# A chunked gated delta rule: the work of one step written in another order on four engines

## The chip, the cores and the metric

The kernel runs on one core of one Trainium2 chip. The metric is the device time of one execution, in microseconds (us). The engines are TensorE (PE in the rows; PEld is its weight load), VectorE (DVE), ScalarE (ACT), GpSimd (POOL) and SyncE (SP), which issues the transfers. Each runs its own program in order, and they meet through semaphores.

## The reference, cut to what matters

The whole is a two-layer model: a gated delta-rule layer with a gated mixture behind it, then attention with a second mixture. The change touches the delta rule alone, which for two batches, 16 key heads, 2 value heads to each, and chunks of tokens computes:

```python
G = cumsum(g);  diff = G[..., :, None] - G[..., None, :]
M = where(strict, b * exp(diff) * (k @ k.T), 0)
A = where(incl, scale * exp(diff) * (q @ k.T), 0)
Tinv = solve_triangular(I + M, I, lower=True)
u0 = Tinv @ (b * v);  w = Tinv @ (b * exp(G) * k)
# step by step over the chunks of a head:
u = u0 - w @ S
o = A @ u + qd @ S
S = exp(gC) * S + kd.T @ u
```

Ahead of it stand the projection of the inputs to q, k, v and z, a causal convolution of four taps and SiLU; behind it a normalisation of `o`, a gate `silu(z)` and the output projection.

## The kernel before

`delta_phase` walks 128 steps (`STEPS`): 16 key heads times 8 chunks of 128 tokens. A step holds 2 batches and 2 value heads, so four matrices of 128 x 128 (`M`), which lie side by side as 512 columns of one PSUM bank (`bank[0]` to `bank[7]`) or one SBUF tile. Every engine runs the same loop `turns`, whose `body(i, p, live)` is written out by hand as a list of calls. Iteration i works at once on step i, on step i - 1 and on step i - 2; `p` is the parity of i and `q` that of i - 1. Outside the loop four iterations at either end are written out. There is no planner: the order of calls in the four `body` functions is the order of the work.

The inverse of I + M is grown from 2 x 2 blocks to 32 x 32 in four levels, l = 1 to 4. A level is a loop over three engines:

- TensorE: `turn_blocks(l - 1)` transposes the inverse so far (`r_first` or `r_cmp`) into `bank[6]`, and `level_block(l)` multiplies it (`r_blk`) with `m_cmp`.
- VectorE: `blocks_t` copies the transpose to `t_cmp`, and `join_block(l)` writes the product under a mask into `z_neg`.
- TensorE: `grow_block(l)` multiplies `t_cmp` and `z_neg` into `bank[7]`.
- ScalarE: `grown_compact(l)` copies that to `r_cmp`, for the next transpose, and `grown_blocks(l)` copies it in four pieces to `r_blk` (at level 4 to `r_inv`), for the next level.

Ahead of level 1 stand `mix` (VectorE, the masked and decayed `m_neg`), `compact_m` (ScalarE, `m_cmp`), `first_level` (VectorE, `r_first`) and `expand_first` (ScalarE, `r_blk`). Behind level 4 stand `level_pair`, `join_pair`, `grow_pair`, `grown_pair` (64 x 64), then `turn_level_half`, `turned_half`, `copy_half`, `grow_half`, `grown_half` (128 x 128). `updates` gives u, `state_update` and `states` the next state, `attend` and `outputs` the output `o`.

Between these hops TensorE does the large independent products: `project_a` and `project_b` (512 columns), `project_z`, `keys_state`, `queries_state`, `keys_keys`, `project_output` (256 columns).

`o` then goes through GpSimd and ScalarE: `gate_outputs` (GpSimd, `gated`, 512 columns), `gated_sums` (ScalarE, four squares with sums), `output_norms` and `scale_outputs` (GpSimd, `scaled`, 512 columns), `turn_output` (TensorE). The third GpSimd operation of 512 columns is `row_differences` (`decay`), which `distances` on ScalarE waits for. `scales` on GpSimd makes the small factors that `mix` needs, out of `square_sums` on ScalarE.

The transfers are issued by SyncE alone (`chunk`, `weights`, `weights_z`, `weights_out`, `load_taps`), in program order, each behind the waits written ahead of it. The change does not touch them.

Of the kernel before, what the change touches and what calls it, by code (L numbers as in the profile page):

```python
# [351 lines left out]
def delta_phase(nc, A, sh, sem):  # L352

    with ExitStack() as ctx:
# [179 lines left out]
        def _(pe):  # L534
# [9 lines left out]
            def project_a(i, p):  # L544

                need(pe, dve_rhs, i)
                if isinstance(i, int) and i == 0:
                    pe.wait_ge(act_ra, 2)
                project(pair(i, p), 2 * p, pe_pa)

            def project_b(i, p):

                need(pe, dve_qs, i)
                if isinstance(i, int) and i == 0:
                    pe.wait_ge(act_rb, 2)
                project(pair(i, p), 2 * p + 1, pe_pb)
# [13 lines left out]
            def keys_keys(n, pn):  # L570

                need(pe, dve_o, n - 1)
# [13 lines left out]
            def queries_state(n, pn):  # L586

                need(pe, act_rb, n + 3, STEPS)
# [17 lines left out]
            def turn_v(n, pn):  # L606

                pe.wait_ge(dve_sv, n + 1)
                need(pe, dve_y, n)
# [4 lines left out]
            def turn_blocks(l, n):  # L614

                if l == 0:
                    pe.wait_ge(dve_r0, n + 1)
                    need(pe, dve_t, TURNS * n)
                else:
                    pe.wait_ge(act_rc, GROWN * n + l)  # L620
                    pe.wait_ge(dve_z, GROWN * n + l)
                pe.transpose(bank[6][:, P:2 * P], (r_first if l == 0 else r_cmp)[:], ident).then_inc(pe_tr, 1)  # L622

            def level_block(l, n):
# [4 lines left out]
                pe.wait_ge(dve_t, TURNS * n + l)  # L629
# [4 lines left out]
            def grow_block(l, n):  # L634
# [3 lines left out]
                if l == 1:  # L638
                    need(pe, act_rh, n)
# [50 lines left out]
            def updates(n):  # L690
# [3 lines left out]
                pe.wait_ge(act_vb, n + 1)  # L694
# [4 lines left out]
            def state_update(n, pn):  # L699

                pe.wait_ge(act_ue, n + 1)
# [5 lines left out]
            def attend(n, pn):  # L707
# [3 lines left out]
                need(pe, dve_kqk, n + 2, STEPS)  # L711
# [38 lines left out]
            def body(i, p, live):  # L750
                q = 1 - p
                if live(1):
                    turn_blocks(2, i - 1)
                if live(0):
                    keys_tokens(i, p)
                if live(1):
                    level_block(3, i - 1)
                    keys_state(i - 1, q)
# [11 lines left out]
                if live(1):  # L770
                    turn_blocks(4, i - 1)
                    level_pair(i - 1, q)
                if live(0):
                    project_z(i, p, 1)
                if live(1):
                    grow_pair(i - 1)
                if live(p - 2):
                    project_a(i, p)
                if live(1):
                    turn_level_half(i - 1, q)  # L780
                if live(p - 2):
                    project_b(i, p)
                if live(0):
                    turn_blocks(0, i)
                if live(1):
                    grow_half(i - 1)
                if live(0):
# [24 lines left out]
        def _(act):  # L812
# [28 lines left out]
            def square_sums(n):  # L841

                need(act, pl_rn, 2 * n - 1)
# [1445 lines left out]
```

## Time and profile before

| | us |
|---|---|
| median of 3 runs | 4473.76 |
| lowest and highest | 4470.61, 4477.01 |
| the profiled execution, its own time | 4474.5 |
| its span, first to last instruction | 4472.5 |

The delta stage fills the span from about 130 us to 3035 us. A profile lists instructions by engine with their start, their length and, in square brackets, how long the engine sat idle before them and what released it. Instructions of one line that follow each other are merged into one row ("x4"). On TensorE the difference between the starts of two rows is what a group really costs there, since matmuls overlap at their ends.

### The profile page before, as it was taken

Reading aid. Unit: us, or ns where it says so; the run is one execution under the profiler, and the core shown is the slowest. Engines: PE = TensorE matmul, PEld = TensorE weight load, DVE = VectorE, ACT = ScalarE, POOL = GpSimd, SP = SyncE. Lnnn points to the kernel's source line nnn. Section 1 sums busy time; section 2 is a strip of 40 time slices with the busy share of each in tenths; the row PEclk is TensorE's granted clock in tenths of the full one; section 3 lists DMA queues with packets and bytes.
Section 4 is the critical chain, followed back from the end, with each engine's and each line's share of the span. In section 5 each row is a group of like instructions: output and inputs, shape, how many; then the busy total and the mean of one; then the engine's idle time right before and its main releaser. Section 6 shows DMA issues by size and latency. Waiting matters only on the chain. (4 is left out here: it accounts for less than half of the span.)

```text
span 4472.5 us, 98729 instructions
## 1 busy us (share of the span) xinstructions
PE 4001.9 (89%) x29300; PEld 2257.7 (50%) x29300; DVE 3340.3 (75%) x7312; ACT 3006.7 (67%) x9812; POOL 1000.7 (22%) x1600
## 2 busy tenths in 40 slices
PE   4799999999999999999999999985579999997999
PEld 4455555555555555555555555554413232232445
DVE  5788888888888888888888888865688888883333
ACT  0588888888888888888888888871137677774211
POOL 1133333333333333333333333321100000000221
PEclk7899999999999999999999999997779999998999
DMA  2110101100101001001010011100010000001000
GB/s 74 37 34 24 34 29 29 33 29 29 33 24 33 29 29 33 29 29 33 24 33 29 29 33 29 29 15 20 18 30 17 20 15 15 15 15 44 5 5 10
DMA packets 146517, 120.05 MB, mean 27 GB/s; under 512 B 55873, under 2 KB 122945, under 8 KB 146002
## 3 DMA queue, kind: packets, MB, share of 16 engines
q1 hardware_dynamic: 146386, 118.45, 9.4%
q8 instruction: 65, 1.06, 0.1%
q14 instruction: 66, 0.54, 0.0%
HBM read 74.45 MB, written 6.29 MB: 18 GB/s over the span
## 5 line engine op out<-in xcount | busy, mean ns | idle before, releaser
L1788 ACT ACTIVATE probs<-s_ps 128x512 f32<-128x512 f32 x1024 | 556.5, 598 | 277.2 <-PE s_ps L1722 271.2
L1860 DVE TENSOR_REDUCE row_max<-m_ps 128x1 f32<-128x1024 f32 x512 | 607.4, 1216 | 101.4 <-PE m_ps L1711 101.4
L1242 POOL TENSOR_TENSOR gated<-o,z_silu 128x512 f32<-128x512 f32 x128 | 210.4, 1644 | 1697.1 <-DVE o L1118 1683.0
L1011 DVE SCALAR_TENSOR_TENSOR conv<-raw,taps,conv 128x512 f32<-128x512 f32 x768 | 549.2, 742 | 0.0
L540 PE MATMUL bank<-h_res,w_qkv 128*128 (+1 forms) x1024 | 509.5, 621 | 8.9 <-DMA w_qkv<-in_L_attn_W_qkvz 8.9
L1067 DVE COPY_PREDICATED z_neg<-block_masks_sb,bank 128x512 f32<-128x512 int32 x512 | 373.9, 730 | 127.1 <-PE bank L631 109.2
L1062 DVE COPY t_cmp<-bank 128x128 f32<-128x128 f32 x640 | 184.7, 289 | 361.1 <-PE bank L622 360.7
L891 ACT ACTIVATE r_blk<-bank 32x128 f32<-32x128 f32 x1536 | 406.1, 264 | 13.6
L1722 PE MATMUL s_ps<-q_rows,k_rows 99*128 99x512 bf16 x1024 | 316.0, 385 | 25.7 <-DVE attended L1820 11.7
L1711 PE MATMUL m_ps<-k_rows,q_rows 96*128 96x512 bf16 x1024 | 286.5, 396 | 42.2 <-DMA k_rows<-ones_row 30.3
L736 PE MATMUL bank<-w_out,o_t 128*128 (+1 forms) x1024 | 289.8, 406 | 12.4 <-ACT o_t L940 0.8
L601 PE MATMUL bank<-w_z,h_in 128*128 128x256 f32 x1024 | 289.7, 406 | 0.0
L925 ACT ACTIVATE u_end<-bank,gate_end 128x128 f32<-128x128 f32 x512 | 146.4, 369 | 201.2 <-PE bank L696 201.2
L1738 PE MATMUL pv_ps<-probs,v_unit 128*32 128x512 f32 x2048 | 275.4, 610 | 1.1 <-ACT probs L1788 0.7
L1722 PEld LDWEIGHTS s_ps<-q_rows,k_rows 99*128 99x128 bf16 x1024 | 98.6, 97 | 349.2 <-ACT probs L1788 225.3
L631 PE MATMUL bank<-r_blk,m_cmp 128*32 128x128 f32 x4096 | 218.7, 283 | 55.9 <-DVE t_cmp L1062 45.0
L641 PE MATMUL bank<-z_neg,t_cmp 128*32 128x128 f32 x4096 | 219.0, 286 | 48.6 <-DVE z_neg L1067 47.4
L540 PEld LDWEIGHTS bank<-h_res,w_qkv 128*128 128x128 f32 x1024 | 175.0, 190 | 168.7 <-issue 160.2
L878 ACT ACTIVATE r_blk<-r_first 32x128 f32<-32x128 f32 x512 | 157.4, 307 | 102.3 <-DVE r_first L1057 97.8
L736 PEld LDWEIGHTS bank<-w_out,o_t 128*128 128x128 f32 x1024 | 174.7, 190 | 84.5 <-issue 68.8
L601 PEld LDWEIGHTS bank<-w_z,h_in 128*128 128x128 f32 x1024 | 174.7, 190 | 44.8 <-issue 25.6
L641 PEld LDWEIGHTS bank<-z_neg,t_cmp 128*32 128x32 f32 x4096 | 81.4, 108 | 201.1 <-DVE z_neg L1067 187.4
(263 smaller groups left out, 8521.1 us busy)
## 6 DMA issues: line engine op xcount, KB each, us to landing
h_in<-h_res SPq DMA_DIRECT2D x128, 256.0 KB, 2.6
decay<-gate_sums SPq DMA_DIRECT2D x128, 256.0 KB, 3.4
q_rows<-qk_rows SPq DMA_DIRECT2D x288, 32.0 KB
w_qkv<-in_L_attn_W_qkvz SPq DMA_DIRECT2D x16, 512.0 KB, 3.8
w_z<-in_L_attn_W_qkvz SPq DMA_DIRECT2D x16, 256.0 KB, 2.9
w_out<-in_L_attn_W_out SPq DMA_DIRECT2D x16, 256.0 KB, 3.1
wmod<-in_L_wmod SPq DMA_DIRECT2D x2, 1536.0 KB, 8.2
qk_rows<-qk_parts SPq DMA_DIRECT2D x16, 192.0 KB, 2.2
```

Source lines behind the costliest of these rows:

```text
L540: mm = pe.matmul(bank[ct % 2][:], w_qkv[:, k, ct * P:(ct + 1) * P], sh.h[:, k, bass.ds(c0 * (B * P), 2 * B * P)], start=(k == 0), stop=(k ...
L601: mm = pe.matmul(bank[2][:, b * 256:(b + 1) * 256], h_in[pn][:, k, b, :], w_z[:, k, :], start=(k == 0), stop=(k == KT - 1))
L641: mm = pe.matmul(bank[7][SB * b:SB * (b + 1), 0:P], t_cmp[:, SB * b:SB * (b + 1)], z_neg[l][:, b * P:(b + 1) * P], start=True, stop=True)
L736: mm = pe.matmul(bank[3][:, b * 256:(b + 1) * 256], o_t[:, b * RATIO + r, :], w_out[:, bass.ds(kh % 2, 1), r * DIM:(r + 1) * DIM].rearrang ...
L891: ins = act.activation(dst[rows, :, rows], head_cols(bank[7][rows, 0:P]), ACT.Copy)
L1011: dve.scalar_tensor_tensor(conv[j][:, a], src, w, conv[j][:, a], ALU.mult, ALU.add).then_inc(dve_conv, 1)
L1067: dve.copy_predicated(z_neg[l][:].rearrange("p (b m c) -> p b m c", b=NB, m=M), sh.block_masks[:, l - 1].rearrange("p (m c) -> p m c", m=M ...
L1711: mm = pe.matmul(m_ps[t % 2][:, hf * 512:(hf + 1) * 512], q_rows[p][0:DATA, hq, h, qt * P:(qt + 1) * P], k_rows[p][0:DATA, hf * 512:(hf + ...
L1722: pe.matmul(ring(u, p, ("s", slot, h))[:], k_rows[p1][:, kc * P:(kc + 1) * P], q_rows[p1][:, hq, h, :], start=True, stop=True).then_inc(mm ...
L1738: mm = pe.matmul(pv_ps[32 * h:32 * h + 32, :], v_unit[buf][:, kc, :], probs[slot % 2][:, h, :], start=(kc == 0), stop=(kc == KC - 1))
L1788: act.activation(probs[slot % 2][:, h, :], ring(u, p, ("s", slot, h))[:], ACT.Exp, scale=float(HD) ** -0.5).then_inc(exp, 1)
L1860: dve.tensor_reduce(row_max[hq][:, t % 16:t % 16 + 1], m_ps[t % 2][:], AX.X, ALU.max).then_inc(red, 1)
```

## The change

The same operations run in another order on TensorE, ScalarE, VectorE and GpSimd. The borders of an iteration are moved: level 3 of step i is now finished on TensorE at the end of iteration i, and the squares of `gated` are summed at the end of iteration i on ScalarE. In time, GpSimd's order becomes: `scales` of a step, `gate_outputs`, `row_differences`, `output_norms`, `scale_outputs`. Before, it was `scales`, `gate_outputs`, `output_norms`, `row_differences`, `scale_outputs`. Waits that the new order makes needless are dropped from TensorE's functions, and some are added. The diff, cut to what changes:

```diff
 def project_a(i, p):
-    need(pe, dve_rhs, i)
-    if isinstance(i, int) and i == 0:
-        pe.wait_ge(act_ra, 2)
 def project_b(i, p):
-    need(pe, dve_qs, i)
-    if isinstance(i, int) and i == 0:
-        pe.wait_ge(act_rb, 2)
 def keys_tokens(n, pn):
-    need(pe, dve_s, n - 1)
 def keys_keys(n, pn):
-    need(pe, dve_o, n - 1)
+    pe.wait_ge(dve_sq, n + 1)
 def keys_state(n, pn):
-    need(pe, act_ra, n + 3, STEPS)
 def queries_state(n, pn):
-    need(pe, act_rb, n + 3, STEPS)
+    need(pe, dve_s, n)
 def project_z(n, pn, b):
-        need(pe, act_xt, n - 2)
 def turn_v(n, pn):
-    need(pe, dve_y, n)
 def turn_blocks(l, n):
-        need(pe, dve_t, TURNS * n)
-        pe.wait_ge(dve_z, GROWN * n + l)
 def level_block(l, n):
-    pe.wait_ge(dve_t, TURNS * n + l)
 def grow_block(l, n):
-    if l == 1:
-        need(pe, act_rh, n)
 def level_pair(n, pn):
-    need(pe, act_k, n + 2, STEPS)
-    need(pe, act_sq, n + 2, STEPS)
 def updates(n):
-    pe.wait_ge(act_vb, n + 1)
 def state_update(n, pn):
+    pe.wait_ge(act_k, n + 1)
 def attend(n, pn):
-    need(pe, dve_kqk, n + 2, STEPS)
 def turn_output(n):
-    need(pe, dve_zs, n + 3, STEPS)
 def project_output(n, b):
-        need(pe, act_u, n + 2, STEPS)
-        need(pe, act_ue, n + 2, STEPS)
...
 def body(i, p, live):
     q = 1 - p
-    if live(1):
-        turn_blocks(2, i - 1)
     if live(0):
         keys_tokens(i, p)
     if live(1):
-        level_block(3, i - 1)
+        turn_blocks(3, i - 1)
+        queries_state(i - 1, q)
+        need(pe, dve_t, TURNS * (i - 1) + 4)
+        level_block(4, i - 1)
+    if live(0):
+        keys_keys(i, p)
+    if live(1):
+        grow_block(4, i - 1)
+    if live(0):
+        project_z(i, p, 0)
+    if live(1):
+        turn_blocks(4, i - 1)
+        turn_v(i - 1, q)
+        level_pair(i - 1, q)
+    if live(p - 2):
+        need(pe, dve_qs, i - 1 + 1)
+        project_b(i, p)
+    if live(1):
+        grow_pair(i - 1)
         keys_state(i - 1, q)
-        grow_block(3, i - 1)
-        queries_state(i - 1, q)
-        turn_blocks(3, i - 1)
-        turn_v(i - 1, q)
-        level_block(4, i - 1)
-    if live(0):
-        keys_keys(i, p)
-    if live(1):
-        grow_block(4, i - 1)
-    if live(0):
-        project_z(i, p, 0)
-    if live(1):
-        turn_blocks(4, i - 1)
-        level_pair(i - 1, q)
-    if live(0):
+        turn_level_half(i - 1, q)
+    if live(0):
+        turn_blocks(0, i)
         project_z(i, p, 1)
-    if live(1):
-        grow_pair(i - 1)
+        need(pe, dve_t, TURNS * (i) + 1)
+        level_block(1, i)
+    if live(1):
+        grow_half(i - 1)
     if live(p - 2):
+        need(pe, dve_rhs, i - 1 + 1)
         project_a(i, p)
-    if live(1):
-        turn_level_half(i - 1, q)
-    if live(p - 2):
-        project_b(i, p)
-    if live(0):
-        turn_blocks(0, i)
-    if live(1):
-        grow_half(i - 1)
-    if live(0):
-        level_block(1, i)
+    if live(0):
+        need(pe, act_rh, i - 1 + 1)
+        grow_block(1, i)
     if live(1):
         updates(i - 1)
     if live(0):
-        grow_block(1, i)
+        turn_blocks(1, i)
     if live(2):
+        need(pe, dve_zs, i + 1, STEPS)
         turn_output(i - 2)
+    if live(0):
+        need(pe, dve_t, TURNS * (i) + 2)
+        level_block(2, i)
+    if live(1):
+        attend(i - 1, q)
+    if live(0):
+        grow_block(2, i)
     if live(1):
         state_update(i - 1, q)
     if live(0):
-        turn_blocks(1, i)
-    if live(1):
-        attend(i - 1, q)
-    if live(0):
-        level_block(2, i)
+        turn_blocks(2, i)
     if live(2):
         project_output(i - 2, 0)
     if live(0):
-        grow_block(2, i)
+        need(pe, dve_t, TURNS * (i) + 3)
+        level_block(3, i)
     if live(2):
         project_output(i - 2, 1)
+    if live(0):
+        grow_block(3, i)
 turns(pe, body)
 @block.scalar
 def square_sums(n):
+    act.wait_ge(pe_kt, n + 1)
 def grown_blocks(l, n):
+    act.wait_ge(pe_inv, GROWN * n + l)
...
 def body(i, p, live):
     q = 1 - p
-    if live(1):
-        grown_compact(2, i - 1)
-        grown_blocks(2, i - 1)
-    if live(0):
-        key_rows(i, p)
-    if live(2):
-        gated_sums(i - 2)
+    if live(0):
+        distances(i, p)
     if live(1):
         grown_compact(3, i - 1)
         grown_blocks(3, i - 1)
     if live(0):
         square_sums(i)
-    if live(1):
-        value_rows(i - 1, q)
+        key_rows(i, p)
+        decays(i, p)
+    if live(1):
         grown_compact(4, i - 1)
         grown_blocks(4, i - 1)
-    if live(0):
-        distances(i, p)
-        decays(i, p)
+        value_rows(i - 1, q)
+    if live(0):
+        compact_m(i, p)
     if live(1):
         grown_pair(i - 1)
     if live(0):
+        expand_first(i)
+    if live(1):
+        turned_half(i - 1)
+    if live(0):
         gates_tanh(i)
-        compact_m(i, p)
-    if live(1):
-        turned_half(i - 1)
-    if live(0):
-        expand_first(i)
     if live(1):
         grown_half(i - 1)
-        update_ends(i - 1, q)
-        update_rows(i - 1)
+    if live(-p):
+        conv_tanh(1 - p, 8 * i + 16)
     if live(0):
         grown_compact(1, i)
         grown_blocks(1, i)
+    if live(1):
+        update_rows(i - 1)
+        update_ends(i - 1, q)
     if live(2):
         output_rows(i - 2)
-    if live(-p):
-        conv_tanh(1 - p, 8 * i + 16)
+    if live(0):
+        grown_compact(2, i)
+    if live(p - 2):
+        raw_copy(pair(i, p), 2 * p, pe_pa, i + 3, act_ra)
+    if live(0):
+        grown_blocks(2, i)
     if live(p - 2):
         raw_copy(pair(i, p), 2 * p + 1, pe_pb, i + 3, act_rb)
-        raw_copy(pair(i, p), 2 * p, pe_pa, i + 3, act_ra)
+    if live(1):
+        gated_sums(i - 1)
 turns(act, body)
 @block.vector
...
     def conv_ops(*ops):
         if convolving:
+            if 0 in ops:
+                need(dve, dve_sq, i + 1)
+                need(dve, dve_sv, i)
             for n in ops:
                 convolve(i + p, 1 - p, 8 * i + 8, i + 2, n)
     conv_ops(0)
     if live(1):
+        blocks_t(3, i - 1)
+    conv_ops(1)
+    if live(1):
+        join_block(4, i - 1)
+    conv_ops(2)
+    if live(1):
+        query_rows(i - 1, q)
+    if live(0):
+        key_products(i)
+    if live(1):
+        blocks_t(4, i - 1)
+    if live(0):
+        mix(i, p)
+    if live(1):
+        join_pair(i - 1)
+    conv_ops(3, 4)
+    if live(0):
+        first_level(i)
+    conv_ops(5)
+    if live(1):
+        copy_half(i - 1)
+    if live(0):
+        blocks_t(0, i)
+    if live(1):
         residues(i - 1, q)
-        blocks_t(4, i - 1)
-    if live(0):
-        key_products(i)
-    if live(1):
-        join_pair(i - 1)
-    conv_ops(1)
-    if live(0):
-        mix(i, p)
-    conv_ops(2, 3)
-    if live(0):
+    conv_ops(6, 7)
+    if live(0):
+        join_block(1, i)
+        gates_silu(i, p)
         weights_t(i, p)
-        first_level(i)
-    conv_ops(4)
-    if live(1):
-        copy_half(i - 1)
-    if live(0):
-        gates_silu(i, p)
-        blocks_t(0, i)
-    conv_ops(5, 6)
-    if live(0):
-        join_block(1, i)
-    conv_ops(7)
-    if live(0):
-        blocks_t(1, i)
-    if live(1):
-        states(i - 1, q)
-    if live(0):
-        join_block(2, i)
-    if live(1):
-        outputs(i - 1, q)
     if live(-1):
         silu_keys(i + 1, q)
     if live(0):
+        blocks_t(1, i)
+        join_block(2, i)
+        silu_values(i, p)
+    if live(1):
+        outputs(i - 1, q)
+    if live(0):
         blocks_t(2, i)
+    if live(1):
+        states(i - 1, q)
+    if live(0):
         join_block(3, i)
-        silu_values(i, p)
     if live(2):
         add_output(i - 2)
-    if live(0):
-        blocks_t(3, i)
-        query_rows(i, p)
-        join_block(4, i)
 turns(dve, body)
 dve.wait_ge(dve_y, STEPS + 1)
...
     pool.tensor_tensor(scaled[:], gated[:], o_rnorm[:].unsqueeze(2).to_broadcast([P, M, P]), ALU.mult).then_inc(pl_x, 1)
     pool.wait_ge(pl_x, n + 1)
-row_differences(0, 0)
 def body(i, p, live):
     q = 1 - p
+    if live(1):
+        scales(i - 1, q)
     if live(2):
+        gate_outputs(i - 2, p)
+    if live(0):
+        row_differences(i, p)
+    if live(2):
+        output_norms(i - 2)
         scale_outputs(i - 2)
-    if live(0):
-        scales(i, p)
-    if live(1):
-        gate_outputs(i - 1, q)
-        output_norms(i - 1)
-    if live(-1):
-        row_differences(i + 1, q)
 turns(pool, body)
```

## Rows read from the trace of the kernel before

**Rows 1.** The page's head: span of the profiled execution.
```profile
span 4472.5 us, 98729 instructions
```

**Rows 2.** Busy time by stretch: us, busy (count) by engine, granted clock, DMA share, GB/s.
```profile
1000.00:1500.00 500.00, 471.64 (x4061) 293.70 (x4060) 409.96 (x970) 406.89 (x1475) 154.39 (x249) 1.00 0.10 29
```

**Rows 3.** One line's instructions: ns min/median/max, first and last start.
```profile
L1242 POOL TENSOR_TENSOR gated<-o,z_silu x128: 1263/1649/1660, 190.9 to 3022.6; 128x512 f32<-128x512 f32 x128
```

**Rows 4.** Timeline of TensorE: start, length, engine, line, operation, [idle before].
```profile
1520.83 0.27 PE L622 MATMUL bank<-masks_sb,r_first 128*128 128x128 f32 x1
1521.14 0.45 PE L686 MATMUL bank<-z_half,t_half 64*64 64x64 f32 x8
1521.93 0.42 PE L631 MATMUL bank<-r_blk,m_cmp 128*32 128x128 f32 x8 [0.35 <-DVE t_cmp L1062]
...
1523.80 0.43 PE L641 MATMUL bank<-z_neg,t_cmp 128*32 128x128 f32 x8 [0.35 <-DVE z_neg L1067]
...
1530.51 0.42 PE L631 MATMUL bank<-r_blk,m_cmp 128*32 128x128 f32 x8
1530.86 1.13 PE L582 MATMUL bank<-state,qkv 128*128 128x256 f32 x4
1531.92 0.43 PE L641 MATMUL bank<-z_neg,t_cmp 128*32 128x128 f32 x8
1532.28 1.13 PE L590 MATMUL bank<-state,qkv 128*128 128x256 f32 x4
...
1536.74 0.27 PE L622 MATMUL bank<-masks_sb,r_cmp 128*128 128x128 f32 x1
1537.32 0.29 PE L654 MATMUL bank<-r_inv,m_neg 32*32 32x32 f32 x16 [0.31 <-ACT r_inv L891]
```

**Rows 5.** Timeline of VectorE, same columns.
```profile
1520.71 0.28 DVE L1082 COPY z_half<-bank 128x128 f32<-128x128 f32 x1
...
1521.70 1.40 DVE L1011 SCALAR_TENSOR_TENSOR conv<-raw,taps,conv 128x512 f32<-128x512 f32 x2
1523.03 0.71 DVE L1067 COPY_PREDICATED z_neg<-block_masks_sb,bank 128x512 f32<-128x512 int32 x1
...
1528.12 0.85 DVE L1118 SCALAR_TENSOR_TENSOR o<-bank,rnorm,qs 128x256 f32<-128x256 f32 x2
1528.89 0.68 DVE L1017 SCALAR_TENSOR_TENSOR qkv<-conv_tanh,conv 128x512 f32<-128x512 f32 x1
...
1538.74 1.13 DVE L1042 SCALAR_TENSOR_TENSOR m_neg<-decay,beta_r,kqk 128x128 f32<-128x128 f32 x4
```

**Rows 6.** Timeline of GpSimd at the same place.
```profile
1529.05 1.65 POOL L1242 TENSOR_TENSOR gated<-o,z_silu 128x512 f32<-128x512 f32 x1 [13.24 <-DVE o L1118]
...
1533.52 1.04 POOL L1216 TENSOR_TENSOR decay<-decay,gate_in 128x512 f32<-128x512 f32 x1
```

**Rows 7.** Timeline of ScalarE.
```profile
1532.42 0.28 ACT L884 ACTIVATE r_cmp<-bank 128x128 f32<-128x128 f32 x1 [0.31 <-PE bank L641]
1532.59 1.09 ACT L891 ACTIVATE r_blk<-bank 32x128 f32<-32x128 f32 x4
...
1537.20 0.63 ACT L829 ACTIVATE decay<-decay 128x512 f32<-128x512 f32 x1
```

**Rows 8.** Groups of instructions, 1500 to 1600 us: busy, mean ns.
```profile
L934 ACT ACTIVATE gated_sq<-gated 128x128 f32<-128x128 f32 x20 | 5.9, 297 | 0.0
```

**Rows 9.** Timelines of VectorE and GpSimd at the stage's ends.
```profile
152.52 1.02 POOL L1227 TENSOR_TENSOR rnorm<-rnorm,pw 128x4 f32<-128x4 f32 x1
153.00 0.48 DVE L1008 TENSOR_SCALAR conv<-raw,taps 128x512 f32<-128x512 f32 x1
...
154.23 1.92 DVE L1042 SCALAR_TENSOR_TENSOR m_neg<-decay,beta_r,kqk 128x128 f32<-128x128 f32 x4 [0.76 <-POOL beta_r L1233]
...
154.59 1.15 POOL L1216 TENSOR_TENSOR decay<-decay,gate_in 128x512 f32<-128x512 f32 x1
...
3002.97 1.27 POOL L1242 TENSOR_TENSOR gated<-o,z_silu 128x512 f32<-128x512 f32 x1 [13.74 <-DVE o L1118]
```

More of the change, by code:

```diff
@@ L756, in body @@
                 if live(1):
-                    level_block(3, i - 1)
-                    keys_state(i - 1, q)
-                    grow_block(3, i - 1)
+                    turn_blocks(3, i - 1)
                     queries_state(i - 1, q)
-                    turn_blocks(3, i - 1)
-                    turn_v(i - 1, q)
+                    need(pe, dve_t, TURNS * (i - 1) + 4)
                     level_block(4, i - 1)
@@ L771, in body @@
                     turn_blocks(4, i - 1)
+                    turn_v(i - 1, q)
                     level_pair(i - 1, q)
-                if live(0):
-                    project_z(i, p, 1)
+                if live(p - 2):
+                    need(pe, dve_qs, i - 1 + 1)
+                    project_b(i, p)
                 if live(1):
                     grow_pair(i - 1)
-                if live(p - 2):
-                    project_a(i, p)
-                if live(1):
+                    keys_state(i - 1, q)
                     turn_level_half(i - 1, q)
-                if live(p - 2):
-                    project_b(i, p)
                 if live(0):
                     turn_blocks(0, i)
+                    project_z(i, p, 1)
+                    need(pe, dve_t, TURNS * (i) + 1)
+                    level_block(1, i)
                 if live(1):
                     grow_half(i - 1)
+                if live(p - 2):
+                    need(pe, dve_rhs, i - 1 + 1)
+                    project_a(i, p)
                 if live(0):
-                    level_block(1, i)
+                    need(pe, act_rh, i - 1 + 1)
+                    grow_block(1, i)
                 if live(1):
@@ L973, in body @@
                 if live(0):
-                    gates_tanh(i)
-                    compact_m(i, p)
+                    expand_first(i)
                 if live(1):
@@ L978, in body @@
                 if live(0):
-                    expand_first(i)
+                    gates_tanh(i)
                 if live(1):
                     grown_half(i - 1)
-                    update_ends(i - 1, q)
-                    update_rows(i - 1)
+                if live(-p):
+                    conv_tanh(1 - p, 8 * i + 16)
                 if live(0):
@@ L986, in body @@
                     grown_blocks(1, i)
+                if live(1):
+                    update_rows(i - 1)
+                    update_ends(i - 1, q)
                 if live(2):
                     output_rows(i - 2)
-                if live(-p):
-                    conv_tanh(1 - p, 8 * i + 16)
+                if live(0):
+                    grown_compact(2, i)
+                if live(p - 2):
+                    raw_copy(pair(i, p), 2 * p, pe_pa, i + 3, act_ra)
+                if live(0):
+                    grown_blocks(2, i)
                 if live(p - 2):
                     raw_copy(pair(i, p), 2 * p + 1, pe_pb, i + 3, act_rb)
-                    raw_copy(pair(i, p), 2 * p, pe_pa, i + 3, act_ra)
+                if live(1):
+                    gated_sums(i - 1)
             turns(act, body)
@@ L1163, in body @@
                 if live(1):
-                    residues(i - 1, q)
-                    blocks_t(4, i - 1)
+                    blocks_t(3, i - 1)
[5 more added lines that the diff above has]
+                    query_rows(i - 1, q)
                 if live(0):
@@ L1180, in body @@
                 if live(0):
-                    gates_silu(i, p)
                     blocks_t(0, i)
-                conv_ops(5, 6)
+                if live(1):
+                    residues(i - 1, q)
+                conv_ops(6, 7)
                 if live(0):
                     join_block(1, i)
-                conv_ops(7)
+                    gates_silu(i, p)
+                    weights_t(i, p)
+                if live(-1):
+                    silu_keys(i + 1, q)
                 if live(0):
                     blocks_t(1, i)
+                    join_block(2, i)
[3 more added lines that the diff above has]
+                if live(0):
+                    blocks_t(2, i)
                 if live(1):
@@ L1191, in body @@
                 if live(0):
-                    join_block(2, i)
-                if live(1):
-                    outputs(i - 1, q)
-                if live(-1):
-                    silu_keys(i + 1, q)
-                if live(0):
-                    blocks_t(2, i)
                     join_block(3, i)
-                    silu_values(i, p)
                 if live(2):
                     add_output(i - 2)
-                if live(0):
-                    blocks_t(3, i)
-                    query_rows(i, p)
-                    join_block(4, i)
             turns(dve, body)
```

2 lines of the change are left out of this document (removed).

## The prediction

> **What bounds the kernel now.** I read the head of the page first, for the length that the sum is made against [rows 1]: the span is 4472.5 us, the profiled execution took 4474.5 us, 2.0 us more, and the median of the runs shown is 4473.76 us, 0.7 us less than that. Then the busy time by stretch [rows 2]: in the steady part of the delta stage TensorE is busy 471.64 us of 500 (94%), VectorE 82%, ScalarE 81%, GpSimd 31%, at a granted clock of 1.00, the upper of the two levels. So TensorE is the bound, and all that another order can remove is the time in which TensorE waits. Then one line that runs once in a step [rows 3]: from its first to its last start there are 127 steps, (3022.6 - 190.9) / 127 = 22.30 us each.
>
> Then TensorE's timeline over one step, to see where the 22.30 us hold waits [rows 4]. Four places do, and in each the reader should compare the distance between two starts with what the first group costs where nothing is in its way:
> - the transposes at 1520.83 and 1536.74: a transpose of 128 columns costs 0.11 us when more work follows at once (my reading of its neighbours in the same view). Here the next group starts 0.31 us later, as `grow_half` waits for `z_half`, which VectorE copies late [rows 5]: 0.20 us lost. At 1536.74 it is 0.58 us, as `level_pair` waits for `r_inv`: 0.47 us lost.
> - `level_block(1)` waits for `t_cmp`: 0.35 us.
> - `grow_block(1)` waits for `z_neg`: 0.35 us. Its `join_block` started at 1523.03 [rows 5], behind two convolution operations, though the product had been ready sooner.
>
> That is 1.37 us, so TensorE's own work in a step is 22.30 - 1.37 = 20.93 us. No order of the same work is faster than that. The ceiling on the gain is 126 steps x 1.37 = 173 us, which would give 4302 us.
>
> **What a level costs.** From `level_block` to `grow_block` it is 1.41 us (1530.51 to 1531.92), of which TensorE fills 0.35 with the product itself and 1.06 with one group of 256 columns. From `grow_block`'s start `r_cmp` begins 0.50 us later and takes 0.28, so the next transpose can start 0.9 to 1.0 us behind; `r_blk` is done at 1533.68, 1.76 us behind [rows 4, 7]. So each hop is covered if one group of 256 columns stands between product and growth, and about 1.5 us of groups between growth and next product, provided that VectorE and ScalarE take their part at once.
>
> **The new order, part by part.** I put t = 0 at the start of `grow_block(3)` and carry all four orders forward with start-to-start costs from the same views: a group of 256 columns 1.06 us, a projection of 512 columns about 1.9, a convolution operation 0.66, a 512-column operation of VectorE on a bank 0.60 to 0.66.
>
> `keys_tokens` (0.36), `turn_blocks(3)` (0.98, when `r_cmp` is just ready), `queries_state`, `level_block(4)` (2.15, `r_blk` ready at 1.8), `keys_keys`, `grow_block(4)` (3.56; `join_block(4)` runs 2.75 to 3.48). Then `project_z`, the transpose, `turn_v`, `level_pair` at 5.61: `r_inv` is ready at 5.4, so 0.47 us of wait goes. `project_b` covers `join_pair` (done at 7.0), `grow_pair` 7.75, `keys_state`, `turn_level_half` 9.15. Its `grown_pair` stands on ScalarE behind `value_rows` and `compact_m`, which end at 8.05, and is done at 8.8: covered by 0.3. `turn_blocks(0)` 9.55, `project_z`, `level_block(1)` 10.72: `t_cmp` is ready at 10.2, and `expand_first` ends at 10.3: 0.35 us goes. `grow_half` 11.07 finds `z_half` copied at 9.9: 0.20 us goes. `project_a` 11.52 needs `residues`, which end at 11.2. `grow_block(1)` 13.44: `join_block(1)` stands behind two convolution operations again, but now ends at 13.2, since 2.7 us of TensorE's work lie in between: 0.35 us goes.
>
> `updates` 13.80, transpose, `turn_output`, `level_block(2)` 15.71, `attend` 16.06, `grow_block(2)` wanted at 17.05: `join_block(2)` starts at 16.31 and its result is ready at 17.12. So there is a new wait of 0.07 us. `state_update`, transpose, `project_output`, `level_block(3)` 19.6, `project_output`, and `grow_block(3)` of the next step at 21.03. Nothing is covered by less than 0.1 us on this way except `level_block(2)`, which finds `t_cmp` ready at 15.70. The removed waits cost nothing either way: what they waited for is implied by the order, and the added ones stand where the data are due anyway.
>
> **The new wait.** A longer chain crosses the iteration's border, over four engines. `outputs` starts on VectorE at 17.6, ends 0.86 later [rows 5]; GpSimd's `gate_outputs` starts at 18.55, then ScalarE's four squares, then `distances`, and only then `grown_compact(3)`, on which `turn_blocks(3)` hangs. `gated` took 1.65 us at 1529.05 [rows 6]. But there `silu_keys`, which reads two SBUF tiles, ran until 1529.57 [rows 5], and where VectorE ran no such operation `gated` took 1.27 us, and 1.263 at least [rows 3, 9]. In the new order a transposed copy and `states`, both out of a bank, stand beside it. I take 1.27, with 1.65 as the other bound.
>
> [...]
>
> So `gated` ends at 19.8. ScalarE is busy with `r_blk` and `raw_copy` until 20.05, then the four squares take 4 x 0.297 = 1.19 [rows 8], `distances` 0.67 [rows 7]: `grown_compact(3)` can start at 21.9, and is wanted at 21.03 + 0.50 = 21.53. But the transpose is wanted only 0.1 to 0.2 us behind `r_cmp`'s end, so that TensorE loses 0.17 to 0.37 us. I carry 0.2. `row_differences`, 1.04 us [rows 6], ends at 20.9, ahead of `distances`. `scale_outputs` then starts about 1.35 into the new step, beside `blocks_t(3)` and one convolution operation that may be held until 2.4; the next thing due on VectorE is `join_block(4)` at 2.75. Hidden.
>
> **The sum.** 20.93 + 0.07 + 0.2 = 21.20 us a step, against 22.30: 1.10 us less. 126 steady steps (the first and last fill and drain with gaps either way) x 1.10 = 139 us. 4474.5 - 139 = 4336 us. Outside the delta stage nothing changes; the first `row_differences` is no longer issued ahead of the loop, about 1 us once. No transfer becomes critical that I see: `weights_z` is issued once a head behind `states`, now 5.1 us ahead of its use, and such a transfer lands in some 3 us.
>
> **The rivals.**
> - *GpSimd is still slowed.* If `gated` takes 1.65 us, it ends at 20.2 and the squares start 0.25 us later: 21.45 a step, 0.85 x 126 = 107 us less, 4367 us. Against it: nothing with two SBUF tiles runs beside it in the order above.
> - *A small GpSimd operation holds VectorE.* `scales` raises its four columns to a power in 1.02 us [rows 9], at 3.4 to 4.4, and the third convolution operation (two SBUF inputs) is due at 3.5. If it were held until 4.4, `mix` would come 0.9 us late, `compact_m`, `first_level`, `join_block(1)` with it, and less the covers `grow_block(1)` would be 0.7 us late: 21.9 a step, 0.4 x 126 = 50 us less, 4424 us. For it speaks that an operation of 512 columns of GpSimd did hold `mix`, 1.92 us for four pieces [rows 9], against 1.13 in a steady step [rows 5]. Against it: at 153.00 a convolution operation beside this very power took its usual 0.48 us [rows 9]. That one has a single input, so the case stays open. The Trainium skill ("SBUF — State Buffer", Who interferes with whom) would have whichever of the two comes second wait in full; this row does not show that for the power.
> - *Slower.* ScalarE takes the squares ahead of `distances` and `grown_compact(3)`, so that whatever delays `outputs` stands in the level chain with nothing to absorb it. If `outputs`, which is queued behind `silu_values` and waits for `attend`, came more than 1.1 us later than I work out, the whole gain would be gone, and at 1.4 us later the step would be 22.6: 4512 us. Against it: `attend` is done by 17.3, and VectorE has idle time ahead of `blocks_t(2)`.
> - *No change.* TensorE's waits only move: the four of before return as many small ones, where the covers that I find are 0.1 to 0.3 us thin. That needs 1.1 us out of them: 4474 us.
>
> **How the numbers follow.** Forecast, 4336 us with its own range of 4310 to 4356 (about 0.07 to 0.43 us of new waits in a step): 0.60. `gated` still slow: 0.14. The power holds VectorE: 0.12. No change: 0.05. Slower: 0.09. The range of 4305 to 4425 takes in the first three. A measurement of this kernel can't tell a change under 0.2% (9 us) from none. Faster 0.86, same 0.05, slower 0.09.
>
> **What would show it.** In the profile after: a distance of 21.2 us between two `gated`; `gated` near 1.27 us; no wait ahead of `level_pair`, `grow_half`, `level_block(1)`, `grow_block(1)`; a short one ahead of `turn_blocks(3)`, as ScalarE's `distances` comes late; `mix` at 1.13 us. The prediction is wrong if VectorE's third convolution operation grows beside the power, or if ScalarE stands idle ahead of the squares for more than a few tenths.

## The result, and the profile after

The changed kernel takes 4305.14 us (median of 4 runs, 4295.13 to 4314.4) against 4473.11 us before in the same comparison: 0.9622 of it, 95% interval 0.9605 to 0.964, so 168 us less. The forecast was 4336 us, its own range 4310 to 4356, and the whole range 4305 to 4425: the sign and the mechanism were right, but the time lies below both (0.9622 of 4473.76 is 4304.7), as I had worked out 139 us where it is 168. The profiled execution is the slowest of the four, at 4314.4 us.

The time of a step first. The head of the page, and the same views as in [rows 2] and [rows 3], of the kernel after:

```profile
span 4312.6 us, 97405 instructions
```
```profile
1000.00:1500.00 500.00, 492.38 (x4323) 305.04 (x4322) 442.56 (x1025) 433.11 (x1579) 165.72 (x264) 1.00 0.11 32
```
```profile
L1239 POOL TENSOR_TENSOR gated<-o,z_silu x128: 1263/1267/1275, 189.0 to 2844.3; 128x512 f32<-128x512 f32 x128
```

TensorE is now busy 98% of the steady stretch. (2844.3 - 189.0) / 127 = 20.91 us a step, against 22.30 before and 21.20 forecast. `gated` has a median of 1.267 us, as carried. 127 x 1.39 = 177 us are gained in the stage, and the spans differ by 160 only. The rest is in the stages behind it, which the change does not touch: from the last `gated` to the attention's first product it is 280 us before and 289 after, and the products themselves stretch over 781 and 792 us. These two distances wander from one profile to the next, 278 to 289 and 780 to 792 us over the nine kernels profiled here, with no regard to what was changed, which is why medians of runs and steps of the stage are compared below, and no single span.

TensorE's timeline of two steps, at the places that answer to [rows 4]:

```profile
1515.64 0.27 PE L610 MATMUL bank<-masks_sb,r_cmp 128*128 128x128 f32 x1
1515.75 0.60 PE L601 MATMUL bank<-masks_sb,qkv 128*128 128x128 f32 x4
1516.28 0.29 PE L637 MATMUL bank<-r_inv,m_neg 32*32 32x32 f32 x16
...
1521.60 0.42 PE L618 MATMUL bank<-r_blk,m_cmp 128*32 128x128 f32 x8 [0.18 <-ACT r_blk L865]
1521.95 0.45 PE L669 MATMUL bank<-z_half,t_half 64*64 64x64 f32 x8
1522.33 1.98 PE L540 MATMUL bank<-h_res,w_qkv 128*128 x4
1524.27 0.42 PE L626 MATMUL bank<-z_neg,t_cmp 128*32 128x128 f32 x8
1524.62 1.16 PE L678 MATMUL bank<-rhs,r_inv 128*128 128x128 f32 x8
1525.62 0.27 PE L610 MATMUL bank<-masks_sb,r_cmp 128*128 128x128 f32 x1
...
1531.61 0.42 PE L626 MATMUL bank<-z_neg,t_cmp 128*32 128x128 f32 x8
1532.08 0.65 PE L560 MATMUL bank<-masks_sb,qkv 128*128 128x128 f32 x4
1532.57 0.32 PE L610 MATMUL bank<-masks_sb,r_cmp 128*128 128x128 f32 x1
...
1535.54 0.42 PE L626 MATMUL bank<-z_neg,t_cmp 128*32 128x128 f32 x8 [0.37 <-DVE z_neg L1058]
```

None of the four waits of [rows 4] is left as it was. `level_pair` (L637) follows `turn_v` without a gap, `grow_half` (L669) follows its neighbour after 0.35 us, `grow_block(1)` (1524.27) comes directly behind the projection, and `level_block(1)` no longer waits for `t_cmp`. Two other waits stand there, each in every second step: 0.18 us ahead of `level_block(1)`, now for `r_blk`, and 0.37 ahead of `grow_block(4)`.

The timelines of VectorE and GpSimd of the same two steps tell where these come from:

```profile
1514.34 0.60 POOL L1222 TENSOR_TENSOR rnorm<-norms,pw 128x4 f32<-128x4 f32 x1 [0.61 <-ACT square L833]
1515.02 1.01 POOL L1224 TENSOR_TENSOR rnorm<-rnorm,pw 128x4 f32<-128x4 f32 x1
...
1532.18 1.27 POOL L1246 TENSOR_TENSOR o_rnorm<-o_rnorm,pw 128x4 f32<-128x4 f32 x1
1533.53 1.04 POOL L1252 TENSOR_TENSOR scaled<-gated,o_rnorm 128x512 f32<-128x512 f32 x1
...
1535.06 1.01 POOL L1224 TENSOR_TENSOR rnorm<-rnorm,pw 128x4 f32<-128x4 f32 x1
```
```profile
1514.14 0.74 DVE L1002 SCALAR_TENSOR_TENSOR conv<-raw,taps,conv 128x512 f32<-128x512 f32 x1
...
1516.62 1.14 DVE L1033 SCALAR_TENSOR_TENSOR m_neg<-decay,beta_r,kqk 128x128 f32<-128x128 f32 x4 [0.34 <-POOL beta_r L1230]
...
1533.52 1.32 DVE L999 TENSOR_SCALAR conv<-raw,taps 128x512 f32 x1
...
1535.39 0.73 DVE L1002 SCALAR_TENSOR_TENSOR conv<-raw,taps,conv 128x512 f32<-128x512 f32 x1
```

In the first step the third convolution operation (1514.14 to 1514.88) holds GpSimd's small addition `rnorm`, which takes 0.60 us instead of 0.20 and ends 0.06 us behind it, so that `mix` waits 0.34 for `beta_r`, and `level_block(1)` in the end 0.18. In the second step it is the other way round: GpSimd's `scaled` and the second convolution operation start together at 1533.5, and the convolution operation, which reads one SBUF tile only, takes 1.32 us instead of 0.48; `join_block(4)` behind it is late, and `grow_block(4)` waits.

### The profile page after: what moved, and what is told of

The parts are those of the page before. It is cut to its first block and busy times, and to the rows that moved or that the text cites. A ratio compares the mean times of both kernels' runs of the same rounds, so it can differ in the third digit from the quotient of the medians.

```text
span 4312.6 us, 97405 instructions
## 1 busy us (share of the span) xinstructions
PE 3955.9 (92%) x29300; PEld 2214.5 (51%) x29300; DVE 3379.6 (78%) x7312; ACT 3000.0 (70%) x9812; POOL 998.7 (23%) x1600
## 5 line engine op out<-in xcount | busy, mean ns | idle before, releaser
L1239 POOL TENSOR_TENSOR gated<-o,z_silu 128x512 f32<-128x512 f32 x128 | 162.3, 1268 | 1604.0 <-DVE o L1109 1591.2
L715 PE MATMUL bank<-w_out,o_t 128*128 (+1 forms) x1024 | 277.8, 394 | 0.8 <-ACT o_t L928 0.8
L592 PE MATMUL bank<-w_z,h_in 128*128 128x256 f32 x1024 | 278.1, 394 | 0.0
L809 ACT ACTIVATE conv_tanh<-conv 128x1024 f32<-128x1024 f32 x128 | 135.4, 1058 | 86.4 <-DVE conv L1002 86.4
```

Source lines behind the costliest of these rows:

```text
L592: mm = pe.matmul(bank[2][:, b * 256:(b + 1) * 256], h_in[pn][:, k, b, :], w_z[:, k, :], start=(k == 0), stop=(k == KT - 1))
L715: mm = pe.matmul(bank[3][:, b * 256:(b + 1) * 256], o_t[:, b * RATIO + r, :], w_out[:, bass.ds(kh % 2, 1), r * DIM:(r + 1) * DIM].rearrang ...
```

## The experiments

The times are medians; the kernel before took 4477.02 us beside the first four kernels and 4482.15 us beside the other three, so that ratios are compared across the two.

**The dropped waits put back.** The change also drops waits on TensorE. Sixteen a step (the expectation says 17; the one ahead of `turn_blocks(0)` stays out) are put back into the changed kernel, in the new order.

```diff
 def level_pair(n, pn):
     pe.wait_ge(act_rx, TURNS * (n + 1))
+    need(pe, act_k, n + 2, STEPS)
+    need(pe, act_sq, n + 2, STEPS)
...
 def turn_blocks(l, n):
         pe.wait_ge(act_rc, GROWN * n + l)
+        pe.wait_ge(dve_z, GROWN * n + l)
...
 def project_output(n, b):
         pe.wait_ge(act_xt, n + 1)
+        need(pe, act_u, n + 2, STEPS)
+        need(pe, act_ue, n + 2, STEPS)
```

> The changed kernel with 17 waits a step put back on TensorE, all of which its order makes needless. Theory 1 (the order alone made the gain): the waits are met when they are reached, the distance between two gated stays at 20.9 us, the time at 4305 us within 10. Theory 2 (each wait costs TensorE time when it is met, and dropping them is part of what was gained beyond the forecast): some 0.02 to 0.05 us each, 0.3 to 0.8 us a step, 4345 to 4405 us.

Measured: 4300.68 us (4294.79 to 4308.73), 0.9609 (0.9591 to 0.9626), and 20.93 us a step. Theory 1. Waits that are met when they are reached cost nothing here that the runs can tell (some 8 us, or 0.06 us a step), and the gain beyond the forecast is not from dropping them.

**One of the four waits removed alone.** In the kernel before, `join_block(1)` goes ahead of two convolution operations.

```diff
-                conv_ops(5, 6)
                 if live(0):
                     join_block(1, i)
-                conv_ops(7)
+                conv_ops(5, 6, 7)
```

> The kernel before with join_block(1) ahead of two convolution operations. Theory 1 (the places where TensorE waits add up): the 0.35 us ahead of grow_block(1) goes and nothing takes its place, 0.3 to 0.4 us a step, 38 to 50 us less, 4423 to 4435 us. Theory 2 (a wait removed at one place comes back at another, so only a new order as a whole gains): within 0.1 us a step, 4461 to 4473 us.

Measured: 4474.73 us, 0.9996 (0.9987 to 1.0006): no change, and my theory 1 fell. TensorE's timeline of this kernel, one step:

```profile
1500.60 1.16 PE L696 MATMUL bank<-rhs,r_inv 128*128 128x128 f32 x8
1501.69 0.42 PE L641 MATMUL bank<-z_neg,t_cmp 128*32 128x128 f32 x8
1502.05 0.66 PE L722 MATMUL bank<-masks_sb,scaled 128*128 128x128 f32 x4
1503.12 1.13 PE L703 MATMUL bank<-u_end,k_tok 128*128 128x256 f32 x4 [0.41 <-ACT u_end L925]
```

The wait ahead of `grow_block(1)` is gone, as meant, and 0.41 us stands ahead of `state_update` instead. It waits for ScalarE's `update_ends`, which needs `updates`, and neither had become any earlier: `state_update` starts 2.52 us behind `updates` here as it did in the kernel before.

**That second wait covered as well, much as in the change.** It is not quite the new order: there `update_ends` stands behind `grown_blocks(1)`, and `silu_keys` ahead of `blocks_t(1)`. On top of the edit above:

```diff
 # TensorE
-                if live(1):
-                    state_update(i - 1, q)
                 if live(0):
                     turn_blocks(1, i)
                 if live(1):
                     attend(i - 1, q)
+                    state_update(i - 1, q)
 # ScalarE
-                    update_ends(i - 1, q)
                     update_rows(i - 1)
                 if live(0):
                     grown_compact(1, i)
+                if live(1):
+                    update_ends(i - 1, q)
+                if live(0):
                     grown_blocks(1, i)
 # VectorE
-                if live(1):
-                    states(i - 1, q)
                 if live(0):
                     join_block(2, i)
                 if live(1):
+                    states(i - 1, q)
                     outputs(i - 1, q)
```

> The kernel before with join_block(1) ahead of two convolution operations, and with attend ahead of state_update on TensorE, update_rows and grown_compact(1) ahead of update_ends on ScalarE, join_block(2) ahead of states on VectorE, in the manner of the change. Theory 1 (the 0.35 us came back as 0.41 ahead of state_update, which waits for update_ends; with that covered it is gained): 0.25 to 0.4 us a step, 4425 to 4443 us. Theory 2 (it comes back at a third place): 4465 to 4480 us.

Measured: 4534.77 us, 1.0119 (1.0104 to 1.0135), slower by 53 us. Who made TensorE wait in this kernel, 300 to 2600 us, total, times, longest:

```profile
PE bank L736 <- ACT o_t L939: 46.9, 102, 0.5
PE bank L631 <- DVE t_cmp L1063: 35.4, 102, 0.3
PE bank L654 <- ACT r_inv L890: 30.3, 101, 0.3
PE bank L567 <- DVE qkv L1018: 25.5, 101, 0.3
```

The waits at L736 (`project_output`) and L567 (`keys_tokens`) are new. The first is the covered wait at its third place, as theory 2 has it: `output_rows`, which it waits for, starts 4.11 us behind `updates`, against 4.09 in the kernel before, and `project_output` 5.11 us behind, against 5.09. So nothing is won up to there. What is lost stands at the second: `silu_keys` now comes behind `states`, and from `project_output` to `keys_tokens` it is 2.91 us instead of 2.49. That is the 0.42 us by which a step is longer, (3078.2 - 192.5) / 127 = 22.72 against 22.30. What `update_ends` and `silu_keys` at their places of the new order would have given was not run.

**GpSimd's order of before.** In the changed kernel `output_norms` goes ahead of `row_differences`.

```diff
                     gate_outputs(i - 2, p)
+                    output_norms(i - 2)
                 if live(0):
                     row_differences(i, p)
                 if live(2):
-                    output_norms(i - 2)
                     scale_outputs(i - 2)
```

> The changed kernel with GpSimd's output_norms ahead of row_differences, as before the change; all else of the change stays. Theory 1 (the chain outputs, gated, squares, distances, grown_compact(3) crosses the border of the iteration and binds once it is longer): distances then waits for the squares, 0.2 and 1.0 us of output_norms and 1.04 of row_differences, some 2.3 us later, and TensorE loses 1.8 to 2.3 us a step: 4530 to 4595 us. Theory 2 (there is enough slack behind the border): under 0.5 us a step, below 4370 us.

Measured: 4689.97 us, 1.0475 (1.0459 to 1.0491), some 382 us above the changed kernel by the ratios and 213 above the one before; a step takes (3227.4 - 190.5) / 127 = 23.91 us. Theory 1, and dearer than I had said. The chain over the border in this kernel, rows of GpSimd, ScalarE and TensorE in order of time:

```profile
1513.77 0.20 POOL L1244 TENSOR_TENSOR o_rnorm<-o_norm,pw 128x4 f32<-128x4 f32 x1 [1.67 <-ACT gated_sq L922]
1514.05 1.01 POOL L1246 TENSOR_TENSOR o_rnorm<-o_rnorm,pw 128x4 f32<-128x4 f32 x1
1515.02 1.04 POOL L1213 TENSOR_TENSOR decay<-decay,gate_in 128x512 f32<-128x512 f32 x1
...
1516.09 0.63 ACT L815 ACTIVATE decay<-decay 128x512 f32<-128x512 f32 x1 [2.40 <-POOL decay L1213]
1516.63 0.26 ACT L871 ACTIVATE r_cmp<-bank 128x128 f32<-128x128 f32 x1
...
1516.94 0.33 PE L610 MATMUL bank<-masks_sb,r_cmp 128*128 128x128 f32 x1 [2.47 <-ACT r_cmp L871]
```
```profile
1000.00:1500.00 500.00, 447.21 (x3777) 275.37 (x3775) 381.28 (x900) 383.19 (x1381) 144.47 (x231) 0.96 0.10 29
```

Each link starts as the one before it ends, and the 2.40 us that `distances` loses are TensorE's 2.47. The changed kernel's waits of 0.27 us a step are gone in return, so that 2.2 us of the 3.0 a step are waiting. The second view shows the granted clock at 0.96 in the steady stretch, where it is 1.00 in the other kernels. It is not low throughout: in every second step it is at the lower of its two levels (0.5 of the upper) for some 3 us, right behind the long wait. TensorE there, and the same product in a step without the fall:

```profile
1444.52 0.47 PE L610 MATMUL bank<-masks_sb,r_cmp 128*128 128x128 f32 x1 [2.46 <-ACT r_cmp L871]
1444.79 1.91 PE L582 MATMUL bank<-state,qkv 128*128 128x256 f32 x4
```
```profile
1517.11 1.03 PE L582 MATMUL bank<-state,qkv 128*128 128x256 f32 x4
```

From this transpose to `grow_block(4)` it is 3.97 us in the one step and 2.54 in the other, so 0.7 us a step. With the 2.2 us of waiting that is 2.9 of the 3.0.

**`scaled` moved away from the convolution.** In the changed kernel GpSimd takes `scale_outputs` one step later in its order, behind `scales` and behind `blocks_t(0)` on VectorE, so that it starts beside `residues`, which reads a bank.

```diff
                 if live(1):
                     scales(i - 1, q)
+                if live(3):
+                    need(pool, dve_t, TURNS * (i - 1) + 1, TURNS * STEPS)
+                    scale_outputs(i - 3)
                 if live(2):
                     gate_outputs(i - 2, p)
                 if live(0):
                     row_differences(i, p)
                 if live(2):
                     output_norms(i - 2)
-                    scale_outputs(i - 2)
             turns(pool, body)
+            scale_outputs(STEPS - 1)
```

> The changed kernel with scale_outputs moved behind scales and blocks_t(0) of the next step, so that it stands beside residues (out of a bank) and no longer beside two convolution operations of the tensor_scalar form. Theory 1 (GpSimd and VectorE still hold each other up in every second step: c1 took 1.32 us, mix waited 0.34): the wait of 0.37 ahead of grow_block(4) in every second step and of 0.18 ahead of level_block(1) in the other go, 0.1 to 0.28 us a step, 4270 to 4293 us. Theory 2 (these waits are not caused by the port but by the order on VectorE): 4305 us within 8.

Measured: 4272.56 us (4268.6 to 4281.55), 0.955 (0.9536 to 0.9564): 33 us below the changed kernel, and the fastest here. A step takes (2812.6 - 188.0) / 127 = 20.67 us. The steady stretch, and GpSimd and VectorE at the places of the two holds:

```profile
1000.00:1500.00 500.00, 498.18 (x4383) 308.54 (x4382) 441.63 (x1040) 438.77 (x1597) 172.22 (x270) 1.00 0.11 32
```
```profile
1516.29 0.48 DVE L999 TENSOR_SCALAR conv<-raw,taps 128x512 f32 x1
...
1517.68 0.74 DVE L1002 SCALAR_TENSOR_TENSOR conv<-raw,taps,conv 128x512 f32<-128x512 f32 x1
1517.78 1.51 POOL L1224 TENSOR_TENSOR rnorm<-rnorm,pw 128x4 f32<-128x4 f32 x1
...
1519.88 1.14 DVE L1033 SCALAR_TENSOR_TENSOR m_neg<-decay,beta_r,kqk 128x128 f32<-128x128 f32 x4
```

The second convolution operation is back at 0.48 us, `mix` waits for nothing, and TensorE is busy 99.6% with no wait in brackets left between 300 and 2600 us. The third convolution operation still holds GpSimd, now the power: 1.51 us instead of 1.0. That has room. The moved `scaled` itself ends beside the next two convolution operations, which take 1.52 to 1.54 us instead of 1.40, and `grow_block(1)` comes up to 0.1 us later for it.

**`distances` behind the level chain.** On top of that, ScalarE takes `distances` behind `grown_blocks(3)`.

```diff
-                if live(0):
-                    distances(i, p)
                 if live(1):
                     grown_compact(3, i - 1)
                     grown_blocks(3, i - 1)
+                if live(0):
+                    distances(i, p)
```

> The kernel with scale_outputs moved, and distances behind grown_blocks(3) on ScalarE, so that the level chain no longer stands behind the squares and distances. Theory 1 (my forecast: distances costs 0.2 us a step there): 25 us less than the run with scale_outputs moved, 4248 us. Theory 2 (the traces after: the transpose is reached just as r_cmp is ready, so that at most 0.1 us in every second step is to be had): 4262 to 4273 us.

Measured: 4302.24 us, 0.9597 (0.9584 to 0.961): slower than without the edit (0.955), by about 20 us. Neither theory holds. `distances` had hardly been in the way: in the changed kernel the transpose follows `keys_tokens` after 0.49 us in one step (1532.57) and 0.60 in the other. In its old place it filled the time in which ScalarE would have waited for `grow_block(3)`. Now ScalarE stands idle there, and the key squares, on which `scales` and `mix` wait, start 2.44 us behind `grow_block(3)` instead of 1.91. ScalarE's, VectorE's and TensorE's rows of this kernel, where `grow_block(3)` starts at 1505.73:

```profile
1506.23 0.28 ACT L871 ACTIVATE r_cmp<-bank 128x128 f32<-128x128 f32 x1 [0.27 <-PE bank L626]
...
1508.17 0.28 ACT L833 ACTIVATE square<-bank 128x128 f32<-128x128 f32 x1
```
```profile
1511.39 1.14 DVE L1033 SCALAR_TENSOR_TENSOR m_neg<-decay,beta_r,kqk 128x128 f32<-128x128 f32 x4 [0.34 <-POOL beta_r L1230]
```
```profile
1511.36 0.29 PE L637 MATMUL bank<-r_inv,m_neg 32*32 32x32 f32 x16 [0.23 <-ACT r_inv L879]
```

**`gated` made slow again.** In the changed kernel VectorE takes `silu_values`, which reads two SBUF tiles, behind `outputs`, so that it stands beside `gated`, as `silu_keys` did in [rows 5, 6].

```diff
-                    silu_values(i, p)
                 if live(1):
                     outputs(i - 1, q)
                 if live(0):
+                    silu_values(i, p)
                     blocks_t(2, i)
```

> The changed kernel with silu_values (two SBUF inputs) behind outputs on VectorE, so that it stands beside gate_outputs. Theory 1 (a VectorE operation with two SBUF inputs holds GpSimd's 512 columns up, and this is the 1.65 us of before): gated takes 1.6 to 1.7 us instead of 1.27, but starts earlier, as outputs comes up to 0.1 to 0.5 us sooner, so that ScalarE's squares start at most 0.1 us later: 4300 to 4318 us. Theory 2 (the length of gated is what the change gained): 0.38 us a step more, 4345 to 4355 us.

Measured: 4309.65 us (4305.39 to 4313.63), 0.9618 (0.9603 to 0.9632), the ratio of the changed kernel within its interval. VectorE, GpSimd and ScalarE in this kernel:

```profile
1508.48 0.88 DVE L1109 SCALAR_TENSOR_TENSOR o<-bank,rnorm,qs 128x256 f32<-128x256 f32 x2 [0.27 <-PE bank L695]
1509.27 0.68 DVE L1008 SCALAR_TENSOR_TENSOR qkv<-conv_tanh,conv 128x512 f32<-128x512 f32 x1
1509.43 1.65 POOL L1239 TENSOR_TENSOR gated<-o,z_silu 128x512 f32<-128x512 f32 x1 [12.89 <-DVE o L1109]
...
1511.21 0.31 ACT L922 ACTIVATE gated_sq<-gated 128x128 f32<-128x128 f32 x1
```

`gated` takes 1.65 us again, exactly as before the change, and the time stays. Theory 1 for both halves: the operation with two SBUF inputs is what held it, and its length is not where the gain is. The edit also lets `outputs` start 0.2 us earlier in the step, which pays for part of the 0.38; the length alone was not run. The Trainium skill ("SBUF — State Buffer", Who interferes with whom) has this rule, that two SBUF inputs on VectorE hold up a GpSimd operation that reads SBUF; this run is the case for it with one operation moved.

## Why the prediction was right in its mechanism, and which step failed

**TensorE's waits are the stage's cost, and the new order covers them.** Right. The four waits of [rows 4] are gone, three of them with nothing in their place and the one at `level_block(1)` but for 0.18 us in every second step, through distances near those that the walk gave: `level_pair` at 5.45 us behind `grow_block(3)` (5.61 worked out), `grow_block(4)` at 3.49 (3.56). That the waits do not come off one by one was not argued in the prediction: one removed alone gave nothing (0.9996), and a second covered on top of it cost 1.2%. The ceiling of 173 us was worked out as if the waits add up freely; in the old order these two do not. That nothing less than the whole order would do is not shown by two tries.

**The sum's first term was mis-sized.** "TensorE's own work in a step is 20.93 us. No order of the same work is faster than that" is the step that failed. The kernel with `scaled` moved runs at 20.67 us, with the same work. I had counted as work what was waiting in part: in [rows 4] I subtracted only waits that the row itself shows in brackets, or that stood out behind a transpose. Smaller ones show in the distance to the next start, or on the weight load's rows, since the matmuls before them are still ending. Who waited on weight loads, in the kernel before, 300 to 2900 us:

```profile
PEld bank L631 <- ACT r_blk L891: 57.8, 234, 0.2
...
PEld bank L703 <- ACT u_end L925: 27.5, 116, 0.2
```

The places can be read off the two timelines. Three groups of transposes (`keys_tokens`, `turn_v`, `turn_output`), each in front of a product that waits for `r_blk` or `u_end`, cost 0.63 to 0.66 us up to the next start before; the same groups cost 0.49 to 0.60 after. `updates` cost 1.16 in front of `grow_block(1)` with its wait taken off (1.51 - 0.35), and 1.00 in front of a transpose at 1524.62. The first `project_output` came 0.50 to 0.53 us behind the `level_block` ahead of it, where a `project_output` behind a `level_block` comes after 0.35 in the new order. These five places give some 0.6 us a step. Other groups cost more in the new order (`attend` 1.09 us instead of 0.99, the product ahead of it 0.42 instead of 0.36), so that 0.3 us or a little more is left, which is the gap between 20.93 and the 20.6 to 20.67 found. It shows in the walk too: `level_block(2)` was worked out at 15.71 us and came at 15.45 in the first of the two steps. Which part of it is waiting and which the cost of the neighbour that follows is not separated.

**The waits of the new order: the size nearly right, the place wrong.** I carried 0.07 + 0.2 = 0.27 us. Over two steps the trace has 0.37 + 0.18 in brackets, so 0.27 us a step, and 0.44 + 0.25 by the distances between starts, so 0.34; 0.24 of that the moved `scaled` gave back (20.91 to 20.67). But I had put them at `turn_blocks(3)`, behind the squares and `distances`, and at `grow_block(2)`. `turn_blocks(3)` comes 0.49 to 0.60 us behind `keys_tokens`, so that it loses 0.1 at most: the squares start 1.05 us ahead of `grow_block(3)` (0.98 worked out), and `distances` costs 0.52 from start to start, where I used 0.67. The chain itself is real. With GpSimd's old order it costs 2.47 us of TensorE's time in a step; it is met just in time here. (The prediction's 0.17 to 0.37 us should have read 0.17 to 0.27 by its own numbers.)

**What I called hidden.** "Beside one convolution operation that may be held until 2.4; the next thing due on VectorE is `join_block(4)` at 2.75. Hidden." In one step of two this holds. In the other `scaled` starts 1.92 us behind `grow_block(3)` and not 1.35 (1.66 in the first, and the power ahead of it takes 1.27 us here instead of 1.01); the convolution operation ends at 3.23, `join_block(4)` is late, and that is the wait of 0.37.

**The rivals.** `gated` slowed: it did not happen, and would have cost little, not the 31 us that I gave it. The squares wait for ScalarE until 1509.78 anyway, and `gated` ends at 1509.48; 0.38 us more would make them 0.1 us late. By the prediction's own numbers it was 0.15 us too (20.2 against 20.05), not 0.25. The power that holds VectorE: where it was under way when the third convolution operation came (1535.06 and 1535.39), neither was held, 1.01 and 0.73 us. The hold goes the other way, a convolution operation under way delays GpSimd's addition (0.60 us) or its power (1.51), and the price at `level_block(1)` was 0.18 us in every second step, where the rival had 0.7 in each. GpSimd's other power, that of `output_norms`, does meet VectorE: in every second step it takes 1.27 us and the first convolution operation starts 0.34 us late (1532.92), with nothing waited for that the profile shows; which of the two holds the other is open. The slower case, the chain over the border, was the right mechanism with the wrong trigger: not a late `outputs`, but GpSimd's order decides it, and it then gives 4690 us.

**The GpSimd operations beside VectorE's bank operations.** Two parts of this can now be priced. For `gated`, with `outputs` moved ahead as in that run, it is worth nothing that can be measured. For `scaled`, which the change leaves beside convolution operations in SBUF, it is worth 33 us, which the change does not take.

## What to carry to other kernels

When an in-order engine is 94% busy, read its waits from the distances between starts, group by group, and from the rows of its weight loads too: the waits in brackets were 1.0 us of a step here, and a later order found 1.6. Such a wait, removed alone, can come back at the next dependence that has not moved, as it did here twice; carry the whole order forward on all engines and look for the covers. And after a new order is in place, look where GpSimd's long operations now fall beside VectorE's SBUF operations, also at every second step: one moved call gave another 0.8%.

## What the runs showed of the hardware

- GpSimd and VectorE hold each other both ways. A 512-column operation of GpSimd made a convolution operation of the `tensor_scalar` form, with one SBUF tile to read, last 1.32 us instead of 0.48. Beside a VectorE operation with two SBUF inputs that was already under way, a GpSimd addition of four columns lasted 0.60 us instead of 0.20 and ended 0.06 us behind it, and a power of four columns lasted 1.51 instead of 1.0. Not expected was that an operation of four columns is held for so long.
- It depends on who comes first: with the power under way for 0.33 us, the same VectorE operation took its usual 0.73 us and the power its usual 1.01.
- With a wait of 2.5 us on TensorE in each step of 24 us, the granted clock of the steady stretch was 0.96: it fell to the lower of its two levels for some 3 us behind the wait in every second step, and a group of 256 columns took 1.91 us instead of 1.03. With waits of up to 0.45 us (the kernels before, after and with two waits covered) it stayed at 1.00.
- Sixteen more waits a step, all met when reached, cost TensorE nothing that can be measured (0.9609 against 0.9622, the intervals overlap).
